# Reordering the SBUF transfers ahead of an attention layer's first maxima, and the place of some weight splits

## The diff under test

In the second attention the queries' highs go to `qa` alone at first, and their rests (highs to `qb`, lows to `qb`) are issued behind the first key group. GpSimd places the first table's low, then key 0's low, waits until key 0 has landed in `ka`, and places the second table's low, the queries' lows and the other keys' lows. The waits of TensorE, ScalarE and VectorE are rewritten to match: the first maximum waits for the queries in `qa`, the tables' highs and `ka` of key 0; the rest is waited for at the start of `attention`. In the experts' layer three splits (`fc_low` 1 to 3) leave the norm and run behind it.

```diff
+        def place_one(queue, dst, r, t, g, n, a, done):
+
+            for j in range(GH):
+                queue.dma_start(dst[HD * r:HD * r + HD, g, j, :], half_of(2, t, g, n, a)[HD * j:HD * j + HD, :])\
+                    .then_inc(L[2][done], 16)
...
-            for n, (t, g) in enumerate(PLAIN_UNITS[2]):
-                if n == CH:
-                    place_rel_high(2)
-                place_high(2, t, g, n)
+            for g in range(CH):
+                sp.wait_ge(L[2]["hi"], g + 1)
+                place_one(sp, qa, 0, 0, g, g, 0, "q_placed")
+            place_rel_high(2)
+            for g in range(CH):
+                n = CH + g
+                sp.wait_ge(L[2]["hi"], n + 1)
+                place_one(sp, ka, 0, 1, g, n, 0, "first_keys" if g == 0 else f"placed{n % 2}")
+                place_one(sp, kb, 1, 1, g, n, 0, f"placed{n % 2}")
+                if g == 0:
+                    for h in range(CH):
+                        place_one(sp, qb, 0, 0, h, h, 0, "q_rest")
...
-            for n, (t, g) in enumerate(PLAIN_UNITS[2]):
-                if n == CH:
-                    place_rel_low(2)
-                place_low(2, t, g, n)
+            pool.wait_ge(L[2]["prep_read"], REL_AT[2] + SIDE // 4)
+            place_rel(pool, 2, KINDS[2][0], 1)
+            pool.wait_ge(L[2]["lo"], CH + 1)
+            place_one(pool, kb, 0, 1, 0, CH, 1, f"low_placed{CH % 2}")
+            pool.wait_ge(L[2]["first_keys"], 16 * GH)
+            pool.wait_ge(L[2]["rel_low_placed"], 16 * GH)
+            pool.wait_ge(L[2]["prep_read"], REL_AT[2] + REL_TILES)
+            place_rel(pool, 2, KINDS[2][1], 1)
+            for g in range(CH):
+                place_one(pool, qb, 1, 0, g, g, 1, "q_low_placed")
+            for g in range(1, CH):
+                n = CH + g
+                pool.wait_ge(L[2]["lo"], n + 1)
+                place_one(pool, kb, 0, 1, g, n, 1, f"low_placed{n % 2}")
...
-                        pe.wait_ge(lay["placed0"], 16 * PLACES)
-                        pe.wait_ge(lay["placed1"], 16 * PLACES * 2)
+                        pe.wait_ge(lay["q_placed"], 16 * GH * CH)
+                        pe.wait_ge(lay["first_keys"], 16 * GH)
                         pe.wait_ge(lay["rel_placed"], 16 * 2 * GH)
...
                 if l:
-                    for i in range(2):
-                        pe.wait_ge(lay[f"placed{i}"], 16 * PLACES * CH)
+                    pe.wait_ge(lay["q_rest"], 16 * GH * CH)
+                    pe.wait_ge(lay["q_low_placed"], 16 * GH * CH)
+                    pe.wait_ge(lay["placed0"], 16 * PLACES)
+                    pe.wait_ge(lay["placed1"], 16 * (PLACES + GH))
...
                     for i in range(2):
-                        pe.wait_ge(lay[f"low_placed{i}"], 16 * LOW_PLACES * CH)
+                        pe.wait_ge(lay[f"low_placed{i}"], 16 * LOW_PLACES * (1 + i))
...
-                pe.wait_ge(lay["fc_lo"], FC_PARTS - 1)
+                pe.wait_ge(lay["fc_lo"], 1)
...
+                pe.wait_ge(lay["fc_lo"], 2)
                 first_layer(0)
...
                 pe.wait_ge(lay["gelu"], CH * NHALF)
+                pe.wait_ge(lay["fc_hi"], FC_PARTS)
+                pe.wait_ge(lay["fc_lo"], FC_PARTS - 1)
...
-                    if n >= 2:
-                        act.wait_ge(lay[f"placed{n % 2}"], 16 * PLACES * (n // 2))
+                    if n == CH + 2:
+                        act.wait_ge(lay["first_keys"], 16 * GH)
+                        act.wait_ge(lay[f"placed{n % 2}"], 16 * GH)
...
                     fc_low(0, router16[:, 1, :, :], router, router16[:, 0, :, :])
-                    fc_low(1, fc1_16[:, 1, :, :], fc1, fc1_16[:, 0, :, :])
-                    fc_low(2, bias_lo, fc2b, bias_hi)
...
-                else:
-                    fc_low(3, fc2_16[:, 1, :, :], fc2, fc2_16[:, 0, :, :])
...
+                elif l == 1:
+                    fc_low(1, fc1_16[:, 1, :, :], fc1, fc1_16[:, 0, :, :])
+                    fc_low(2, bias_lo, fc2b, bias_hi)
+                    fc_low(3, fc2_16[:, 1, :, :], fc2, fc2_16[:, 0, :, :])
...
-                    if u >= 2:
-                        dve.wait_ge(lay[f"low_placed{u % 2}"], 16 * LOW_PLACES * (u // 2))
+                    if u == CH + 2:
+                        dve.wait_ge(lay[f"low_placed{u % 2}"], 16 * GH)
...
-                        dve.wait_ge(lay["rel_low_placed"], 16 * 2 * GH)
+                        dve.wait_ge(lay["rel_low_placed"], 16 * GH)
```

More of the change, by code:

```diff
@@ L329, in build @@
                                       "fc2_full"]),
-             2: Layer(2, norm_sems + attn_sems + rel_sems),
+             2: Layer(2, norm_sems + attn_sems + rel_sems + ["q_placed", "q_rest", "q_low_placed", "first_keys"]),
              3: Layer(3, norm_sems + [n for n in attn_sems if "placed" not in n] +
@@ L605, in place_low @@
                 place(pool, l, t, g, n, 1)
[L607 to L611, removed]
             for n, (t, g) in enumerate(PLACED_UNITS):
```

## What the kernel has to compute

```python
x = x + _L0_conv_ref(_gn(x), ...)   # attention, q/k/v through 3x3 convolutions
x = x + _L1_conv_ref(_gn(x), ...)   # experts
x = x + _L2_conv_ref(_gn(x), ...)   # attention (the "second attention")
x = x + _L3_conv_ref(_gn(x), ...)   # attention without relative positions

# _L2_conv_ref
qkv = (x.reshape(b, hw, c) @ qkv_w.T + qkv_b).reshape(b, hw, 3, nh, hd)
...
attn = jnp.einsum('bqd,bkd->bqk', q * scale, k)
rel_h = jnp.einsum('bhwc,hkc->bhwk', r_q, rh)
rel_w = jnp.einsum('bhwc,wkc->bhwk', r_q, rw)
attn = attn.reshape(b * nh, h, w, h, w) + rel_h[:, :, :, :, None] + rel_w[:, :, :, None, :]
attn = jax.nn.softmax(attn.reshape(b * nh, hw, hw), axis=-1)
out = jnp.einsum('bqk,bkd->bqd', attn, v)
```

## The kernel as it stood

| | us |
|---|---|
| median of 3 runs | 994.51 (994.49 to 996.32) |
| the profiled execution | 995.83, span 994.0 |
| TensorE matmuls busy | 888.3 (89%) |
| VectorE busy | 640.7 (64%) |
| ScalarE busy | 476.9 (48%) |
| GpSimd busy | 504.7 (51%) |
| granted TensorE clock, mean | 0.938 of full speed |
| granted TensorE clock, 500 to 520 us | 0.66 |
| granted TensorE clock, 520 to 540 us | 1.00 |

### One profiled run, no edit

How to read it: one execution, slowest core, us unless ns; L and a number is a source line. 1 busy time by engine, 2 the same in 40 slices (tenths; PEclk the granted TensorE clock), 3 DMA queues, 4 the chain that set the end, 5 groups by cost and what they waited for, 6 DMA issues and landing times.

```text
span 994.0 us, 13064 instructions
## 1 busy us (share of the span) xinstructions
PE 888.3 (89%) x5390; PEld 341.6 (34%) x5390; DVE 640.7 (64%) x973; ACT 476.9 (48%) x484; POOL 504.7 (51%) x191
## 2 busy tenths in 40 slices
PE   3999987999999997888848999999996989999988
PEld 2335531333333224334623333333233432222223
DVE  4987789666666266556449766666336587777723
ACT  2386552455555541424600555555643526666560
POOL 0011001489899970000310688988940518988890
PEclk9999996899999998876979999999997979999999
DMA  7023613110000004001771000000020000000001
GB/s 222 1 64 66 95 32 88 43 44 12 12 2 12 12 1 138 1 0 30 141 129 51 1 1 12 12 13 1 12 72 24 1 1 1 13 13 10 7 10 63
DMA packets 25043, 36.33 MB, mean 37 GB/s; under 512 B 7628, under 2 KB 14604, under 8 KB 24984
## 3 DMA queue, kind: packets, MB, share of 16 engines
q1 hardware_dynamic: 22424, 29.21, 11.6%
q0 software_dynamic: 2560, 6.30, 3.5%
HBM read 14.80 MB, written 1.57 MB: 16 GB/s over the span
## 4 chain that ended last, share of the span: by engine, by line
PE 68%; DVE 18%; ACT 5%; POOL 4%; issue 2%; DMA 2%; SPq 1%; DVEq 0%; POOLq 0%; ACTq 0%
PE banks L646 68%; DVE negmax_half L1690 6%; DVE negmax_half L1714 4%; POOL probs L588 4%; DVE probs L1654 3%; DMA ka<-stage 1%; DVE xn_o L1579 1%; DVE stats L1852 1%; SPq L427 1%; DVE values L1574 1%; ACT ka L1423 1%; ACT probs L1312 1%; DMA x<-in_x 1%; DVE x L1858 0%; ACT wproj L1282 0%
## 5 line engine op out<-in xcount | busy, mean ns | idle before, releaser
L1714 DVE TENSOR_REDUCE negmax_half<-banks 128x1 f32<-128x512 f32 x384 | 252.4, 688 | 115.7 <-PE banks L646 115.0
L588 POOL TENSOR_TENSOR probs<-probs,arena 128x2048 f32<-128x2048 f32 x52 | 236.0, 4539 | 113.0 <-ACT arena L1473 68.5
L646 PE MATMUL banks<-ka,qa 96*128 96x512 f16 x384 | 155.2, 408 | 19.5 <-DMA ka<-stage 11.4
L1690 DVE TENSOR_REDUCE negmax_half<-banks 128x1 f32<-128x512 f32 x192 | 119.5, 682 | 51.6 <-PE banks L646 51.4
L646 PE MATMUL banks<-qa,ka 97*128 97x512 f16 x384 | 148.5, 387 | 1.2 <-ACT probs L1473 1.2
L646 PE MATMUL banks<-qb,kb 128*128 128x512 f16 x384 | 147.4, 384 | 0.0
L1473 ACT ACTIVATE arena<-banks 128x1024 f32<-128x1024 f32 x100 | 101.7, 1024 | 77.8 <-PE banks L646 73.2
L588 POOL TENSOR_TENSOR probs<-probs,stage 128x2048 f32<-128x2048 f32 x26 | 118.4, 4556 | 11.3 <-ACT stage L1473 8.1
L646 PE MATMUL banks<-xn_o,arena 128*128 128x512 f16 x378 | 92.9, 405 | 14.7 <-DVE xn_o L1579 13.9
L646 PE MATMUL banks<-kb 32*128 32x512 f16 x768 | 85.2, 390 | 15.3 <-DVE negmax_half L1690 11.0
L646 PEld LDWEIGHTS banks<-qa,ka 97*128 97x128 f16 x384 | 37.7, 98 | 104.7 <-ACT arena L1473 31.0
(11 more groups left out here) (229 smaller groups left out, 1229.4 us busy)
## 6 DMA issues: line engine op xcount, KB each, us to landing
probs<-in_wqkv SPq DMA_DIRECT2D x6, 576.0 KB, 5.6
qa<-rinv SPq DMA_DIRECT2D x9, 256.0 KB
qa<-in_wqkv SPq DMA_DIRECT2D x3, 576.0 KB, 8.1
wproj<-in_wproj SPq DMA_DIRECT2D x3, 576.0 KB, 4.1
ka<-in_onehot SPq DMA_DIRECT2D x12, 130.0 KB
x<-in_x SPq DMA_DIRECT2D x3, 512.0 KB, 4.4
kb<-in_onehot SPq DMA_DIRECT2D x12, 128.0 KB
qb<-kb POOLq DMA_DIRECT2D x8, 192.0 KB, 8.0
```

The source lines that it names most:

```text
L588: nc.gpsimd.tensor_tensor(prob(l, b, 0), prob(l, b, 0), prob(l, b, t), ALU.add)\
L646: return nc.tensor.matmul(o, lhs, rhs, start=start, stop=stop, skip_group_check=True)
L1690: nc.vector.tensor_reduce(negmax_half[:, j * QT + tq, h:h + 1], banks[:, GH + j if b == 0 else 6 + n % 2, :], AX.X, ALU.max, negate=True). ...
L1714: nc.vector.tensor_reduce(negmax_half[:, n // 2, n % 2:n % 2 + 1], banks[:, bank_of_maximum(l, b, n), :], AX.X, ALU.max, negate=True).then ...
```

## On the chip

The kernel now needs 0.9% less time.

The changed kernel takes 984.78 us (median of 4 runs, 982.17 to 988.64) against 994.5 us (4 runs, 991.77 to 996.32). The ratio is 0.991 with a 95% interval of 0.9888 to 0.9933: 0.9% faster, clear of the measurement. The profiled execution took 988.64 us, the slowest of the first four, with a span of 986.8 us.

What follows compares the result with a forecast made beforehand. The prediction took TensorE's wait for the second attention's first keys to be bound by transfer bandwidth. Its terms, -10.3 - 2 + 1, about -11.5 us, gave 983.0 us, range 980.5 to 987.0.

Steps and rivals of the forecast that it cites:

- That it is bandwidth: TensorE's 11.40 us wait before the second attention's first maximum was for bandwidth, with transfers busy 90% or more.
- the 4.6 MB given for that stretch: Bytes carried from 485 to 511 us: four relative tables (3.1 MB) and both halves of keys 0 and 1 (1.6 MB).
- The first maximum at 502 us: Second attention: with 2.6 to 2.9 MB to pass, the first maximum starts at about 502 instead of 512.3, 10.3 us earlier.
- 0.67 us from ScalarE: Before the second attention's first maximum: TensorE arrives 0.67 us earlier because ScalarE's third query stops waiting for placements.
- 2 us from a warmer TensorE: Matmuls behind the first maximum: without the long idle, about 2 us lost at a low clock come back.
- The deferred 4.4 MB as a tie, for 1 us: Before the row maxima are multiplied: deferred bytes land at 524 to 530 us, maxima end about 529; 1 us charged.
- the 105 GB/s that would have made the kernel slower: Strongest way to slower: deferred 4.4 MB drain at some 105 GB/s, attention starts about 544 us, 997 us; slower chance 0.02.
- The experts' splits worth nothing: Experts' norm: moving the lows gains nothing, as VectorE idled 1.47 us behind them; new place has 6.53 us free.
- The sum: Whole kernel: -10.3 - 2 + 1, about -11.5 us, all passed on because TensorE's chain follows.

Runs made afterwards that it cites:

- the second set: The changed kernel run again unaltered, against the kernel before: 986.51 against 994.22 us, ratio 0.9924 (0.9904 to 0.9944).

## Review

### Why the prediction was right, and which of its terms were wrong

**The cause.** The kernel became faster because TensorE waits 3.7 us instead of 11.4 us for the first keys of the second attention. The wait was for the transfers' bandwidth. It was shortened in two ways, each shown alone. With only the wait narrowed to the one destination that the first maximum reads, and the order of the transfers as before, the first maximum came 2.6 us earlier and the kernel took 991.2 us against 994.2. With the second relative table's low put back ahead of the keys in the changed kernel, the first maximum came 5.3 us later and the kernel took 991.4 us against the 984.8 and 986.5 of the changed kernel's two sets. The two make 7.9 us, where the first maximum moved by 7.7.

**That it is bandwidth: right.** The transfers were busy at 90% and more throughout the wait, and taking 0.79 MB out of the way returned 5.3 us, at 149 GB/s, a rate that the slices of the trace show. The count behind it was a little high: to 511 us the slices carry 4.3 MB, and the 4.6 MB given for that stretch take in the slice behind it.

**The first maximum at 502 us: mis-sized.** The prediction counted the bytes that still had to pass and put the first maximum at about 502 us, 10.3 us earlier than before. It started at 504.9 us, so that the term of 10.3 us measured 7.4 us by the clock of the traces, 7.7 us from the start of the projections. Two things had been left out. The count of bytes started at 482 us and took in the slice from there to 485 us at 74 GB/s (0.24 MB), most of which was the end of the queries' transfers: with those deferred the slice carried 18 GB/s. And a transfer is not over with its last byte: in a kernel that holds both transfers of the first keys to `kb` until those to `ka` have landed, the queues went idle at about 502.6 us and TensorE started at 504.07 us. On nearly idle queues the queries' transfers took 2.0 us at the median from issue to landing (row: issues, KB each, us to landing):

```profile
qa<-qfull SPq DMA_DIRECT2D x12, 64.0 KB, 2.0
```

The Trainium skill's page "DMA: Bandwidth & Descriptors", section "Anatomy of one DMA — SWDGE (gpsimd) path", states for transfers issued from GpSimd a fixed cost of about 2.0 us and puts most of it into confirming the last write before the semaphore moves. The transfers here were issued from SyncE; their tail of 1.4 us and their 2.0 us in all are of that size.

**0.67 us from ScalarE: wrong.** TensorE was to reach the wait 0.67 us earlier, as ScalarE's third query would no longer wait for placements. It reached it 43.32 us behind the first projection in both kernels. The piece called "issue" in the chain ahead of that query was the rest of a copy of 1.90 us that was already running, as the timeline before shows:

```profile
472.06 1.90 ACT L1282 ACTIVATE wproj<-qfull 128x1024 f16<-128x1024 f16 x1
473.87 1.04 ACT L1382 ACTIVATE qfull<-probs 128x1024 f16<-128x1024 f32 x1
```

and after:

```profile
474.18 1.04 ACT L1407 ACTIVATE qfull<-probs 128x1024 f16<-128x1024 f32 x1
```

The third query starts 16.29 us behind the first projection in both kernels.

**2 us from a warmer TensorE: right in kind, 1.25 us in size.** The prediction took back about 2 us of the time that the matmuls behind the long wait had lost at a low clock. The wait is shorter, and the matmuls behind it still start at the low clock (0.58 us for 512 columns), but they are back at full clock earlier: behind the first maximum 8 matmuls in 3.4 us are on the chain instead of 16 in 6.1 us. The granted clock is 0.50 for the first 5.7 us of them before (to 518.0 us) and for 3.1 us after (to 508.1 us), and 2.6 us less at half the clock are 1.3 us. The row maxima moved by 8.93 us where the first maximum moved by 7.68.

**The deferred 4.4 MB as a tie, for 1 us: it cost nothing.** What was put off had to land before the row maxima are multiplied, and 1 us was charged for a near tie. The drain was forecast for 524 to 530 us and the queues emptied at 528; but VectorE finished the maxima at 532.65 us, not at 529, and the matmuls that wait for both stood idle for VectorE alone, 1.66 us in both traces. From 504.8 to 527.5 us the queues moved 199 GB/s (the mean of seven slices), far from the 105 GB/s that would have made the kernel slower.

**The experts' splits worth nothing: right.** The three weight splits that leave the norm of the experts' layer and run behind it were to gain nothing. VectorE's idle time behind them in the norm grew from 1.47 to 3.21 us, which is what they had filled, and from the moments to the reciprocal the norm takes 7.87 us before and 7.88 us after. From the same moments to the first projection of the second attention it is 69.49 us before and 69.59 us after. With the splits back in the norm, and the queries' transfers to `qb` issued ahead of the tables again as well, the kernel took 985.2 us, against 986.5 us for the changed kernel on the same chip.

**The sum.** Forecast were -11.5 us; the medians give -9.7 us (-7.7 us in the second set), and the trace from the start of the projections -7.5 us. By the trace the time would be 987.0 us, 4 us above the 983.0 forecast; that the first median, 984.8 us, came nearer is in part luck, as the four executions lay between 982.2 and 988.6 us. In the trace the terms are -7.7 us instead of -10.3, -1.25 instead of -2 and nothing instead of +1, and 1.4 us of the gain were lost again, where the prediction passed all of it on. That loss is a net of gains and losses by the clock. The changed kernel's lead from the start of the projections, 8.93 us at the row maxima, is 8.12 us by 545.3 us, since the granted clock, low in both kernels behind the row maxima, comes back to 1.00 only 6.8 us earlier (at 542.2 us against 548.7). It is 8.97 us at the reciprocal in the norm of the last layer:

```profile
759.75 0.18 DVE L1571 RECIPROCAL gn_small<-gn_small 128x3 f32<-128x3 f32 x1 [2.27 <-ACT gn_small L1263]
```

before, and in the changed kernel:

```profile
751.09 0.18 DVE L1592 RECIPROCAL gn_small<-gn_small 128x3 f32<-128x3 f32 x1 [2.27 <-ACT gn_small L1287]
```

The projections behind this norm then run at a granted clock of 0.50 for 6.0 us in the changed kernel (754.6 to 760.7 us) and for 3.9 us before (763.3 to 767.2 us). These 2.1 us more at half the clock cost 1.07 us, and the lead is 7.90 us at the last layer's row maxima and 7.5 us at the end; where the last 0.4 us went was not followed. The busy times around it, changed kernel (length, busy time of TensorE, its weight loads, VectorE, ScalarE and GpSimd, granted clock, the transfers' share, GB/s):

```profile
740.00:750.00 10.00, 5.95 (x31) 4.56 (x29) 7.93 (x16) 0.00 (x0) 0.00 (x0) 0.85 0.19 59
750.00:760.00 10.00, 6.13 (x17) 2.61 (x18) 7.88 (x14) 5.59 (x9) 0.00 (x0) 0.50 0.00 0
```

and kernel before:

```profile
750.00:760.00 10.00, 5.71 (x28) 5.54 (x28) 6.12 (x15) 0.27 (x1) 0.00 (x0) 0.68 0.20 59
760.00:770.00 10.00, 6.72 (x23) 2.71 (x24) 7.66 (x13) 6.00 (x9) 0.00 (x0) 0.64 0.00 0
```

### What to carry to other kernels

When an engine waits for a transfer while the queues are full, count the bytes ahead of it and ask of each whether the waiting instruction reads it; what it does not read can go behind, and the wait itself should name only the transfers that it needs. Deferring what has long landed by then (the queries here) moves nothing, and work taken out of an idle stretch (the experts' splits) gives nothing. Add to the bytes the time from the last of them to the release of the wait, 1.4 us here. Bytes put off must be drained before the next engine asks for them: here there were 5 us to spare.

### What the runs showed of the hardware

- Copies from SBUF to SBUF in pieces of 64 and 192 KB, on two queues, moved 132 to 167 GB/s while the tables were under way (485 to 501 us) and 158 to 226 GB/s while queries, keys and the second low were (505 to 528 us), both with the transfers' share at 90% or more. What makes the difference was not tried. The Trainium skill's page "DMA: Bandwidth & Descriptors", section "Anatomy of one DMA — SWDGE (gpsimd) path", reckons the moving part of a transfer at 436 GB/s. By that page an estimate for 0.79 MB is 1.8 us. Measured were 5.3 us, and the measurement decides; each transfer here writes 32 of the 128 partitions, and whether that is the reason was not tried.
- A wait ended 1.4 us after the queues had gone idle (in the kernel in which nothing is queued beside the first keys' transfers to `ka`: idle at about 502.6 us, TensorE's start at 504.07 us).
- The start of the second attention's projections lay between 453.3 and 458.4 us in these eight traces, though the kernels differ ahead of it at most in where three weight splits stand. TensorE's clock is part of it: the same 14 matmuls took 1.74 us at a granted clock of 1.00 and 3.16 us at 0.50. The Trainium skill's page "TensorE: Matmul & The Clock Gate", section "What's actually happening" of Part 1, says that the monitor behind the clock runs freely and is not reset when a kernel starts. The two durations fit that, and no run here tests it.
- A median of four executions can mislead by some us: with the queries' transfers to `qb` issued ahead of the tables again it was 3.7 us above the changed kernel's, while the traces agree within 0.1 us from the start of the projections to the end.
